# Kernel remainders of a Gaussian splat: who normalises the last third of tile 0, and when tile 1 is normalised and turned

**Profile.** The page is one execution under the profiler, slowest core; times in us unless marked ns, Lnnn a source line. Parts: engine busy times, 40 slices in busy tenths (PEclk is TensorE's granted clock), DMA queues, the critical chain, the costliest instruction groups (busy, mean ns, idle before and its releaser), DMA issues.

```text
span 238.9 us, 3431 instructions
## 1 busy us (share of the span) xinstructions
PE 200.8 (84%) x1321; PEld 126.7 (53%) x1321; DVE 188.7 (79%) x233; ACT 120.2 (50%) x229; POOL 125.6 (53%) x82
## 2 busy tenths in 40 slices
PE   0105889889999999999699991999998999999980
PEld 0004568568888888787244450444454445444450
DVE  1687978997299939999999969999859999138083
ACT  2436997521977549031998245532268323532240
POOL 0758999932800072000199962899940199991000
PEclk9999999999999999999799997699999999999997
DMA  7999500000023270000000969995766922447927
GB/s 192 222 245 216 116 3 0 0 3 11 4 102 110 23 179 3 0 3 0 0 1 3 209 120 237 233 199 106 102 142 154 197 54 47 90 100 201 248 67 187
DMA packets 13188, 24.68 MB, mean 103 GB/s; under 512 B 6754, under 2 KB 7796, under 8 KB 12148
## 3 DMA queue, kind: packets, MB, share of 16 engines
q1 hardware_dynamic: 9332, 19.51, 36.6%
q10 hardware_dynamic: 3840, 4.96, 9.1%
HBM read 6.11 MB, written 4.72 MB: 45 GB/s over the span
## 4 chain that ended last, share of the span: by engine, by line
PE 45%; DVE 22%; ACT 10%; POOL 7%; DMA 7%; issue 3%; ACTq 2%; SPq 2%; DVEq 0%
PE psum L926 23%; PE psum L985 17%; DVE psum L1147 12%; POOL kt L550 7%; DMA x_sb<-in_x_dram 4%; DVE xt_u L1168 3%; ACT cst L718 3%; ACT kt L771 3%; DMA kt<-kt 2%; PE psum L904 2%; DMA small<-small 1%; SPq L438 1%; ACTq L363 1%; DVE ht L1048 1%; DVE x_sb L1209 1%
## 5 line engine op out<-in xcount | busy, mean ns | idle before, releaser
L985 PE MATMUL psum<-xt_u,cv_t 128*128 128x470 f16 (+5 forms) x540 | 108.4, 365 | 8.6 <-DVE xt_u L1168 7.1
L985 PEld LDWEIGHTS psum<-xt_u,cv_t 128*128 128x128 f16 x540 | 53.6, 100 | 63.1 <-issue 8.7
L926 PE MATMUL psum<-kt,xt_u 128*128 128x280 f16 (+14 forms) x648 | 75.8, 273 | 3.5 <-POOL kt L550 3.4
L926 PEld LDWEIGHTS psum<-kt,xt_u 128*128 128x128 f16 x648 | 58.5, 98 | 18.7 <-POOL kt L550 3.9
L1147 DVE SCALAR_TENSOR_TENSOR psum<-xh_t,dwc,psum 128x768 f32<-128x768 f32 (+1 forms) x36 | 64.7, 1820 | 0.7
L771 ACT ACTIVATE kt<-psum,small 128x10 f32<-128x10 f32 (+7 forms) x84 | 30.2, 447 | 50.3 <-PE psum L985 43.3
L1147 DVE SCALAR_TENSOR_TENSOR acc<-xh_t,dwc,acc 128x768 f32<-128x768 f32 (+1 forms) x12 | 22.1, 1868 | 4.2 <-ACT acc L743 4.0
L703 ACT ACTIVATE r_sb<-psum,small 128x480 f32<-128x480 f32 (+1 forms) x20 | 12.0, 635 | 25.9 <-PE psum L926 25.9
L384 POOL TENSOR_TENSOR r_sb<-x_sb 128x1152 f32<-128x1152 f32 x2 | 6.1, 3058 | 27.9 <-DVE x_sb L1068 27.9
L1068 DVE SCALAR_TENSOR_TENSOR x_sb<-r_sb,x_sb 128x960 f32<-128x960 f32 (+1 forms) x8 | 14.0, 1771 | 5.0 <-ACT r_sb L703 5.0
L596 POOL TENSOR_TENSOR hp<-kt 128x1152 f32<-128x1152 f32 x3 | 9.0, 2993 | 13.9 <-DMA kt<-kt 13.9
(11 more groups left out here) (127 smaller groups left out, 211.6 us busy)
## 6 DMA issues: line engine op xcount, KB each, us to landing
ht<-hp SPq DMA_DIRECT2D x16, 288.0 KB, 5.5
kt<-kt ACTq DMA_DIRECT2D x12, 288.0 KB, 4.4
r_sb<-x_sb SPq DMA_DIRECT2D x12, 288.0 KB, 6.3
out_dram<-r_sb SPq DMA_DIRECT2D x12, 288.0 KB, 4.6
x_sb<-in_x_dram SPq DMA_DIRECT2D x4, 576.0 KB, 13.7
x_sb<-in_x_dram SPq DMA_DIRECT2D x4, 288.0 KB, 5.9
x_sb<-in_x_dram SPq DMA_DIRECT2D x4, 192.0 KB, 7.7
cvw<-in_L_conv_cv_w_dram SPq DMA_DIRECT2D x1, 576.0 KB, 16.5
```

What stands on the lines that cost most here:

```text
L926: last = pe.matmul(o[:, lo - r0:hi - r0, c0:c1], xt[:, xs, t % 2, n, :], src[:, lo - ROWS[a][0]:hi - ROWS[a][0], :], start=(first and (xs, ...
L985: last = pe.matmul(o[:, h0 - r0:h1 - r0, c0:c1], cv_t[:, ws, t, :], u[:, b % 2, us, h0 + dr:h1 + dr, c0 + dc:c1 + dc], start=(t == TAP_ORD ...
```

**Starting point.**

| | us |
|---|---|
| median of 3 runs | 240.03 |
| lowest and highest | 239.7 and 240.03 |
| the profiled execution | 240.69 |
| its span | 238.9 |

**Computes.**

```python
x = x + splat(groupnorm(x), sigma_x, sigma_y, opacity)      # x: (4, 32, 96, 96) float32
x = x + wavelet(groupnorm(x), dw, pw, cv)                   # Haar, 3x3 depthwise, 1x1, 3x3, GELU, inverse Haar

# splat: each 96x96 image is cut into four 48x48 patches; each of the 2304 pixels p of a patch
# spreads its normalised value over a Gaussian kernel of its own (48x48, 21x21 not zero)
kt  = translate(pad(exp(-0.5 * (xx2 / sx2 + yy2 / sy2)) / its_max), tx, ty)
out = einsum('bpc,phw->bchw', colors * opacity, kt)
out = clip(out, 0.0, 1.0)
```

**Change tried.** GpSimd no longer normalises the last third of tile 0's pixels: ScalarE does, behind kernel cast 1, with a semaphore of its own (`xh_third`), which turn 3 of tile 0 waits for. GpSimd's two small column operations on the mean move behind the eighteen remainders. The pixel casts of tile 0's turns 0, 1 and 2 stand after kernel casts 1, 2 and 3, and no longer after 0, 1 and 2. Tile 1's normalisation on ScalarE stands after kernel cast 9, and no longer after 6, and tile 1's turns stand after splats 8, 9, 10, 12 and 13, and no longer after 5, 6, 7, 10 and 11. What is computed stays the same.

```diff
--- before.py
+++ after.py
@@ -248,7 +248,7 @@
         mv_done, mv_partner = sem("mv_done"), sem("mv_partner")
         first_count, first_step, first_sq = sem("first_count"), sem("first_step"), sem("first_sq")
         var1, scale1, xh_pool, xh_act = sem("var1"), sem("scale1"), sem("xh_pool"), sem("xh_act")
-        xh_dve = sem("xh_dve")
+        xh_dve, xh_third = sem("xh_dve"), sem("xh_third")
         prod_done, kt_hi_done, kt_lo_done = sem("prod_done"), sem("kt_hi_done"), sem("kt_lo_done")
         tr_done, xt_hi_done, xt_lo_done = sem("tr_done"), sem("xt_hi_done"), sem("xt_lo_done")
         splat_done, relu_done = sem("splat_done"), sem("relu_done")
@@ -294,16 +294,16 @@
 
 
         FIRST_TURNS = {1: 3, 4: 4}
-        NEXT_TURNS = [{5: 0, 6: 1, 7: 2, 10: 3, 11: 4}, {12: 0, 13: 1, 14: 2, 16: 3, 17: 4},
+        NEXT_TURNS = [{8: 0, 9: 1, 10: 2, 12: 3, 13: 4}, {12: 0, 13: 1, 14: 2, 16: 3, 17: 4},
                       {3: 0, 4: 1, 5: 2, 7: 3, 8: 4}, {}]
         TURN_WEIGHTS, FUSE_WEIGHTS = (3, 1), (3, 6)
         EXCHANGE = (1, 6)
 
-        HI_AFTER = {0: [(0, 0)], 1: [(0, 1)], 2: [(0, 2)], 4: [(0, 3)], 6: [(0, 4)],
+        HI_AFTER = {1: [(0, 0)], 2: [(0, 1)], 3: [(0, 2)], 4: [(0, 3)], 6: [(0, 4)],
                     11: [(1, 0)], 12: [(1, 1)], 13: [(1, 2)], 15: [(1, 3)], 16: [(1, 4)]}
         LO_AFTER = {2: [(0, 0)], 3: [(0, 1)], 4: [(0, 2)], 6: [(0, 3)], 8: [(0, 4)],
                     12: [(1, 0)], 13: [(1, 1)], 14: [(1, 2)], 16: [(1, 3)], 17: [(1, 4)]}
-        RIGHT_AFTER = 6
+        RIGHT_AFTER = 9
         POOL_RESULTS = 2
         LOWER_TURN = NJ * HALF // RB // 4
         NORM = PATCH // 3
@@ -531,7 +531,7 @@
 
             def normalise(q):
                 rstd, scale, bias = (gn1[:, 8 * q + n:8 * q + n + 1] for n in range(3))
-                mean, var, negm = (gn1[:, 8 * q + n:8 * q + n + 1] for n in (3, 4, 7))
+                mean, var = (gn1[:, 8 * q + n:8 * q + n + 1] for n in (3, 4))
                 pool.wait_ge(var1, q + 1)
                 link(pool.tensor_tensor(rstd, var, mhalf, ALU.pow))
                 pool.tensor_scalar(scale, rstd, XS, None, ALU.mult)
@@ -539,8 +539,12 @@
                 pool.wait_ge(scale1, q + 1)
                 if q:
                     pool.wait_ge(tr_done, TB)
-                out_, in_ = norm_tile(q, 0, *((0, HALF) if q else (2 * NORM, 3 * NORM)))
-                pool.tensor_scalar(out_, in_, scale, bias, ALU.mult, ALU.add).then_inc(xh_pool, 1)
+                    out_, in_ = norm_tile(q, 0, 0, HALF)
+                    pool.tensor_scalar(out_, in_, scale, bias, ALU.mult, ALU.add).then_inc(xh_pool, 1)
+
+            def mean_columns(q):
+
+                mean, negm = (gn1[:, 8 * q + n:8 * q + n + 1] for n in (3, 7))
                 pool.tensor_scalar(negm, mean, -1.0, None, ALU.mult)
                 pool.tensor_scalar(mom[:, MOM * q + MOM - 1:MOM * (q + 1)], mean, 0.5, None,
                                    ALU.mult).then_inc(negm_done, 1)
@@ -628,8 +632,10 @@
             normalise(0)
             for n in range(CH):
                 kernel_lo(n)
+            mean_columns(0)
             pool.wait_ge(x_in[2], 32 * PB)
             normalise(1)
+            mean_columns(1)
             pool.wait_ge(rows_done, 1)
             column_sums(pool, 0).then_inc(cols_done[0], 1)
             subband_scale(0)
@@ -691,6 +697,11 @@
                 out_, in_ = norm_tile(q, t, *((0, PATCH) if t else (HALF, PATCH) if q else (NORM, 2 * NORM)))
                 act.activation(out_, in_, ACT.Identity, scale=gn1[:, 8 * q + 1:8 * q + 2],
                                bias=gn1[:, 8 * q + 2:8 * q + 3]).then_inc(xh_act, 1)
+
+            def normalise_third():
+
+                out_, in_ = norm_tile(0, 0, 2 * NORM, 3 * NORM)
+                act.activation(out_, in_, ACT.Identity, scale=gn1[:, 1:2], bias=gn1[:, 2:3]).then_inc(xh_third, 1)
 
             def clip_low(t, g):
                 r0, r1 = SPLAT_GROUPS[g]
@@ -790,6 +801,8 @@
                 kernel_hi(n)
                 if n == 0:
                     normalise(0, 0)
+                if n == 1:
+                    normalise_third()
                 if n == RIGHT_AFTER:
                     normalise(0, 1)
                 for t, m in HI_AFTER.get(n, []):
@@ -892,9 +905,9 @@
                     if m == 1:
                         pe.wait_ge(xh_act, 1)
                     if m == 3:
-                        pe.wait_ge(xh_pool, 1)
+                        pe.wait_ge(xh_third, 1)
                 elif m == 0:
-                    pe.wait_ge(xh_act if t % 2 else xh_pool, t + 1 if t % 2 else t // 2 + 1)
+                    pe.wait_ge(xh_act if t % 2 else xh_pool, t + 1 if t % 2 else 1)
                 if t == 2 and m == LOWER_TURN:
                     pe.wait_ge(xh_act, t + 1)
                 if turned_before(at):
```

**Effect.** New time over old: 1.0225, so slower.

| | before, us | after, us |
|---|---|---|
| median | 240.03 (6 runs) | 245.39 (6 runs) |
| lowest and highest | 239.5 and 240.87 | 243.64 and 246.74 |
| the profiled execution | 240.69 | 243.64 |
| its span | 238.9 | 241.8 |
| VectorE busy | 188.7 | 193.1 |

The changed kernel is slower: the ratio is 1.0225, with a 95% interval of 1.0196 to 1.0255, about 5.4 us; that it is slower is clear of the noise, that it is slower by more than 2% is not quite. The execution that was profiled is the fastest of the six, so its trace shows less than the medians do: 3.9 us of shift where the last images are convolved, of which 1 us comes back in the last 30 us.

What follows compares the result with a forecast made beforehand. GpSimd's eighteen kernel remainders were taken to set the pace until the first splat ends, then TensorE past 100 us. Remainder 4's +0.6 and +0.1 for late statistics gave +0.7 us: 240.7 us, range 239.3 to 241.7.

Steps and rivals of the forecast that it cites:

- GpSimd's earlier start is not kept: Start of tile 0's splat: remainder 0 could begin about 1.8 us earlier, at 19.3 us, but remainders 2 to 4 wait for operands.
- Remainder 4 comes 0.6 us late: Tile 0's splat: pixel cast 0 and products 3 and 4 come 1.1 us later, so remainder 4 begins near 27.1, not 26.53.
- The later normalisation of tile 1 only keeps pace: ScalarE in tile 0's splat: everything behind remainder 4 hangs on it as before, so moving this 2.29 us normalisation gains nothing.
- VectorE is about 4 us late with the statistics: Pair 1, behind tile 0's splat: idle stretches of 1.25 and 4.48 us absorb most of the lateness; 0.1 us added.
- The way to the other side: Tile 0's splat: pixel cast 0 does not delay product 3, GpSimd keeps 1.8 us, loses half: 239.1 us; chance of faster 0.17.

**Why the prediction was wrong.**

The prediction was 240.7 us, slower by 0.7, with a range of 239.3 to 241.7. The direction was right, and the size was not: the median rose from 240.03 to 245.39 us. Below, a remainder is GpSimd's subtraction for one chunk of the kernel, a cast is ScalarE's step ahead of it, a turn is TensorE's transpose of pixels, and the statistics are VectorE's twelve operations on the second pair of images.

**Main cause.** Most of the 5.4 us is lost behind tile 0's splat, because VectorE reaches two pieces of work late: the scaling of the depthwise weights, by 5.2 us, and the statistics of pair 1, by 5.9 us. Both stand in its list behind the pixel remainders of tile 1, which follow tile 1's turns, which the change put two or three splats later; 1.6 of the 5.2 us are tile 0's splat itself coming late. With the scaling and eight of the twelve statistics moved ahead, into VectorE's waits for the turns, and everything else left as changed, the kernel took 241.46 us against 240.25 for the kernel before: 3.9 us of the median are gone. The traces show it too. From the start of the 69 matmuls that end tile 0's splat to the start of the 93 in a row in tile 3's splat it was 32.78 us before, 35.03 us in the changed kernel and 32.74 us with the two pieces early. The two edits of tile 1 alone (its normalisation and its turns later), in the kernel before, took 243.37 us against 240.01. The rest is tile 0's part: alone, with tile 1 as it stood before, it took 243.34 us against 240.31. The two parts do not add up, since tile 1's later place also saves 1.2 us in tile 0's splat.

**Where being late cost.** Two limits lie on top of each other, and taking away the second alone gained nothing.
- The depthwise scaling is the head of a chain of four small transfers, store and broadcast twice over, by which the row of scales for the 3x3 weights comes back. SyncE's queue issues them at 43.67, 51.35, 58.63 and 66.18 us before, and at 48.83, 56.12, 62.82 and 71.14 us after. VectorE takes up the scaling of the 3x3 weights at 71.65 us before and at 75.52 us after. None of the four landed in under 4.5 us before, or under 4.0 us after, so the last one had at most 1.0 us to spare before, and at most 0.4 us after.
- Late statistics make GpSimd's normalisation late, and with it the column sums of tile 0. They ran from 60.89 to 65.05 us before, where they already lengthened VectorE's residual of tile 1 (2.12 us, and 1.16 us with GpSimd idle beside it), and from 65.05 to 70.13 us after, on top of that residual (65.56 us, 2.60 us long) and its first row sum (2.44 instead of 0.66 us). With GpSimd's column sums held, in the kernel before, until VectorE could begin this residual, and nothing else changed, it took 243.97 us against 240.01.

In the changed kernel with GpSimd's column sums held until VectorE was through with its residual and sums of tile 1, the overlap was gone, VectorE waited 3.03 us for the row of scales, and the kernel took 247.36 us. With only nine of the twelve statistics moved ahead and the depthwise scaling left late, the overlap was gone too, VectorE waited 2.30 us for the row, and it took 244.95 us. The depthwise scaling moved ahead alone was not tried.

The issue of the first store and of the last broadcast (SPq is SyncE's queue), the statistics, GpSimd's first column sum and the scaling of the 3x3 weights, in the kernel before:

```profile
43.67 0.33 SPq L497 DMA_DIRECT2D scratch<-small  x1
44.19 5.60 DVE L1023 BATCH_NORM_STATS2 small<-x_sb 128x6 f32<-128x384 f32 x12
...
60.89 2.10 POOL L392 TENSOR_TENSOR hp<-r_sb 128x1152 f32<-128x1152 f32 x1
66.18 0.32 SPq L503 DMA_DIRECT2D cst<-scratch  x1
71.65 1.35 DVE L1108 TENSOR_TENSOR cvw<-cvw,cst 128x1152 f32<-128x1152 f32 x1
```

The same in the changed kernel:

```profile
48.83 0.33 SPq L497 DMA_DIRECT2D scratch<-small  x1
50.09 5.61 DVE L1036 BATCH_NORM_STATS2 small<-x_sb 128x6 f32<-128x384 f32 x12
...
71.14 0.32 SPq L503 DMA_DIRECT2D cst<-scratch  x1
75.52 1.35 DVE L1121 TENSOR_TENSOR cvw<-cvw,cst 128x1152 f32<-128x1152 f32 x1
```

The overlap in the changed kernel's timeline of VectorE and GpSimd:

```profile
65.05 2.10 POOL L392 TENSOR_TENSOR hp<-r_sb 128x1152 f32<-128x1152 f32 x1
...
65.56 2.60 DVE L1081 SCALAR_TENSOR_TENSOR x_sb<-r_sb,x_sb 128x960 f32<-128x960 f32 x1 [1.92 <-ACT r_sb L714]
...
67.11 3.02 POOL L393 TENSOR_TENSOR hp<-r_sb 128x1152 f32<-128x1152 f32 x1
...
68.21 2.44 DVE L384 TENSOR_TENSOR r_sb<-x_sb 128x480 f32<-128x480 f32 x1
```

**The steps of the prediction, one by one.**
- *GpSimd's earlier start is not kept.* Right, and for the reason given. GpSimd began remainder 0 at 19.50 instead of 21.11 us, and then waited 2.01 us for cast 1.
- *Remainder 4 comes 0.6 us late, because ScalarE's first pixel cast, and with it VectorE's products 3 and 4, come 1.1 us late.* The way was right and the size was not: it came 1.60 us late. The step took VectorE's third of the normalisation at the 0.68 us that it took before. Beside remainder 0, a GpSimd operation with two inputs, it took 1.56 us, and everything behind it in VectorE's list moved by 0.9 us. With a wait put in that held remainder 0 until this third was done, it took 0.68 us again, and remainder 4 came 0.64 us late (7.82 us behind the start of VectorE's third, 7.18 before), which is the 0.6 us of the prediction; at the 69 matmuls it was 0.76 us. One reading was off without harm: ahead of remainder 4 GpSimd had idled in the kernel before, for 0.36 us at remainder 1.
- *The later normalisation of tile 1 only keeps pace.* Right for tile 0's splat in the changed kernel's trace: GpSimd has no wait behind remainder 4. With tile 1's normalisation and turns put back, GpSimd waited 0.99 us for cast 7, and the splat ended 1.2 us later.
- *VectorE is about 4 us late with the statistics, and its idle stretches absorb this, but for 0.1 us.* This is the step that failed. The lateness was seen (it was 5.9 us, statistics from 50.09 instead of 44.19 us: 1.6 us from tile 0's part, 3.6 us from the later turns, and 0.7 us because the scaling ahead of them took 1.14 instead of 0.40 us beside GpSimd's remainder), and VectorE's own idle time was indeed enough: its residual of tile 1 began 1.6 us late, no more than the splat. What was not asked is what else hangs on the work that is late. The transfers start from it, and GpSimd's column sums are released by it. In place of the 0.1 us stood 2.25 us in the trace, and 3.9 us of the median came back when the late work was moved ahead.
- *The way to the other side* (VectorE's product 3 is not held up by the first pixel cast, 239.1 us) did not come about: product 3 waited for pixel remainder 0.

What stays open: the changed kernel's six times spread over 3.1 us, only the fastest was seen in a trace, and the medians differ by 1.5 us more than the 3.9 us of that trace. Two things that vary between the traces would lengthen it. One is the landing of a small store (7.1 to 9.2 us). The other is how long TensorE runs slowly at the start of tile 0's splat: in two other traces where this stretch of the program is as changed, the 69 matmuls began 31.55 and 31.96 us behind VectorE's third, against 30.86 us in the changed kernel's trace, with GpSimd waiting 0.85 us for cast 5. How much of the 1.5 us each has was not measured.

**What to carry to other kernels.**

When a change makes an engine late and its idle time seems to cover this, follow the late operations outward and not only the engine: which transfers start from them, and which other engine's work do they release, into whose time. A small transfer chain that starts from a tiny operation (two of 0.15 us here) wants that operation as early in the list as its data allow, ahead of work that waits for another engine. And the duration of a VectorE operation, read from a trace, holds only with the GpSimd operation that ran beside it there: here one of 0.68 us became one of 1.56 us.

**What the runs showed of the hardware.**

- VectorE's `tensor_scalar` of 128x768 float32 took 0.68 us beside GpSimd's `tensor_scalar`, and 1.55 or 1.56 us beside its `tensor_tensor` of 1.07 us, in all five traces where the two began within 0.1 us of each other. VectorE's `tensor_tensor` of 480 columns with both inputs in SBUF rose from 0.66 to 2.44 us beside GpSimd's sums, while the kernel products, with one input in PSUM, kept their time beside the remainders. The Trainium skill ("SBUF — State Buffer", section "Who interferes with whom") has VectorE and GpSimd share a pair of ports that one of them holds for a whole instruction, with VectorE drawn in when it has two SBUF inputs or runs in a two-port mode. The sums agree with this: in the changed kernel the row sum of 2.44 us ended 0.5 us behind the GpSimd sum that it had run beside. So does the kernel before, where it was GpSimd that waited: its `tensor_scalar` of 768 columns took 1.38 us there, and alone it does 1152 columns in 1.36 us. The same section lets the issue order decide who is blocked. By the records VectorE began 0.06 us ahead of GpSimd in the kernel before and 0.07 us ahead in the changed one, and lost only in the second, so starts that close do not tell from a trace who will wait. A `tensor_scalar` of 10 columns (the depthwise scaling) took 0.40, 1.14 and 2.41 us in three traces, and in each it ended within 0.1 us of the end of a GpSimd remainder.
- A store of 0.5 KB from 128 partitions took 7.1 to 9.2 us from issue to landing, and the broadcast behind it 3.7 us or more. The Trainium skill ("DMA: Bandwidth & Descriptors", section "Latency and other measured facts") speaks of a fixed cost of about 2 us for a transfer. Here the measurement decides: two round trips of such a row took 22.9 us or more in the quickest trace (stores of 7.09 and 7.22 us, and 4.3 us or more for each broadcast).
- TensorE's first twelve matmuls of the splat took 1.83 us in the kernel before, 2.63 us in the changed one and up to 3.09 us in others, though the granted clock reads 1.00 in all of these stretches. Between 29 and 30 us, 13 matmuls ran in the changed kernel and 6 in one of the traces with 3.09 us. What ends this slow stretch was not tested.
